# Attention with relative positions: scores placed nine tiles ahead of values, one value tile and one score tile in turn

**Trace summary.** One profiled execution on the slowest core, in us unless ns is written; L12 is line 12 of the kernel. 1 busy time (PEld: TensorE's weight loads), 2 busy tenths in 40 slices (PEclk: granted clock), 3 DMA queues, 4 the chain that ended last, 5 costly groups with the idle time before them and its releaser, 6 DMA issues. The chain is left out here.

```text
span 4816.0 us, 215103 instructions
## 1 busy us (share of the span) xinstructions
PE 3308.5 (69%) x90020; PEld 2761.2 (57%) x90020; DVE 3129.4 (65%) x3712; ACT 2298.9 (48%) x2601; POOL 815.8 (17%) x1300
## 2 busy tenths in 40 slices
PE   4766645037778777677878767788877677777822
PEld 2333423036777776567777656777776567777722
DVE  4655532957777767777776677777676777676722
ACT  1112211235565555565655556655555655555610
POOL 0112232101111111121111111211111211111120
PEclk9887767568899999889999988999998889999966
DMA  5663112153333333333333333333333333333333
GB/s 97 155 166 94 54 50 94 46 173 106 105 99 100 100 100 101 106 97 98 98 97 101 100 104 105 101 100 100 99 104 101 97 101 96 98 102 104 86 108 113
DMA packets 570162, 488.27 MB, mean 101 GB/s; under 512 B 204598, under 2 KB 437295, under 8 KB 568837
## 3 DMA queue, kind: packets, MB, share of 16 engines
q1 hardware_dynamic: 525958, 449.27, 34.1%
q0 software_dynamic: 38912, 19.01, 1.6%
q10 hardware_dynamic: 4224, 4.19, 0.2%
HBM read 397.16 MB, written 77.23 MB: 99 GB/s over the span
## 5 line engine op out<-in xcount | busy, mean ns | idle before, releaser
L1267 DVE TENSOR_TENSOR mxr<-mxr,slots 128x1024 f32<-128x1024 f32 x896 | 1096.9, 1224 | 683.3 <-ACT slots L1188 667.2
L1188 ACT ACTIVATE slots<-spp 128x1024 f32<-128x1024 f32 x1024 | 1039.3, 1023 | 861.7 <-PE spp L981 856.4
L1192 ACT ACTIVATE slots<-slots 128x1024 f32<-128x1024 f32 x1024 | 1060.2, 1051 | 194.5 <-DVE slots L1278 189.9
L1278 DVE TENSOR_TENSOR slots<-slots,mb 128x1024 f32<-128x1024 f32 x960 | 1138.7, 1220 | 12.9 <-ACT slots L1188 12.9
L1248 POOL DMA_DIRECT2D relative_sums<-rsum x1024 | 576.7, 563 | 3116.3 <-DVE rsum L1299 2974.4
L981 PE MATMUL spp<-qst,kt 102*128 102x64 bf16 x16384 | 714.4, 198 | 423.6 <-DMA kt<-in_sel 220.7
L981 PEld LDWEIGHTS spp<-qst,kt 102*128 102x128 bf16 x16384 | 589.3, 101 | 561.1 <-issue 424.7
L990 PE MATMUL spp<-qbd,tks 128*128 128x64 f16 x23040 | 829.3, 196 | 45.2 <-issue 44.3
L1021 PE MATMUL ro<-tvs,slots 128*32 128x64 f32 x30720 | 618.3, 231 | 282.8 <-issue 166.5
L1029 PE MATMUL pvps<-slots,vt 128*17 128x128 f32 x16384 | 680.6, 291 | 184.4 <-issue 176.4
L990 PEld LDWEIGHTS spp<-qbd,tks 128*128 128x128 f16 x23040 | 772.3, 100 | 56.6 <-issue 55.2
(11 more groups left out here) (169 smaller groups left out, 2332.7 us busy)
## 6 DMA issues: line engine op xcount, KB each, us to landing
kt<-k_parts SPq DMA_DIRECT2D x1024, 192.0 KB
vt<-v_rows SPq DMA_DIRECT2D x1024, 68.0 KB, 2.3
qbd<-q_pair SPq DMA_DIRECT2D x128, 256.0 KB
kt<-in_sel SPq DMA_DIRECT2D x1024, 12.0 KB
relative_sums<-rsum POOLq DMA_DIRECT2D x1024, 4.0 KB, 2.2
v_rows<-vs SPq DMA_DIRECT2D x48, 272.0 KB, 3.6
q_parts<-part SPq DMA_DIRECT2D x96, 128.0 KB, 2.0
k_parts<-part SPq DMA_DIRECT2D x96, 128.0 KB, 2.0
```

Source lines behind the costliest of these rows:

```text
L1188: nc.scalar.activation(slot(g2, SCORE[m]), spp[:, m % 2], ACT.Copy).then_inc(S["stored"], 1)
L1192: nc.scalar.activation(slot(g2, USE[m]), slot(g2, USE[m]), ACT.Exp).then_inc(S["prob"], 1)
L1267: nc.vector.tensor_tensor(mx[:], mx[:], slot(g2, SCORE[m]), ALU.max).then_inc(S["mxd"], 1)
L1278: nc.vector.tensor_tensor(tile, tile, mb[:], ALU.subtract).then_inc(S["sub"], 1)
```

**Old kernel.**

| what | value |
|---|---|
| median of 3 runs | 4816.64 us (4815.19 to 4833.71) |
| the profiled execution | 4817.72 us, its span 4816.0 us |
| PE busy | 3308.5 us (69%) |
| VectorE (DVE) busy | 3129.4 us (65%) |
| ScalarE (ACT) busy | 2298.9 us (48%) |
| GpSimd (POOL) busy | 815.8 us (17%) |
| DMA | 488.27 MB, mean 101 GB/s |

**Reference program.**

```
def _L0_attn_ref(x, Wq, bq, Wk, bk, Wv, bv, Wo, bo, relative_k, relative_v):
    ...
    rel_pos = jnp.arange(L)[None, :] - jnp.arange(L)[:, None] + (MAX_LEN - 1)
    rel_k = relative_k[rel_pos]
    rel_v = relative_v[rel_pos]
    scale = 1.0 / np.sqrt(dk).astype(np.float32)
    scores = jnp.einsum('bhld,bhrd->bhlr', Q, K) * scale
    scores = scores + jnp.einsum('bhld,lrd->bhlr', Q, rel_k)
    attn = jax.nn.softmax(scores, axis=-1)
    out = jnp.einsum('bhlr,bhrd->bhld', attn, V)
    out = out + jnp.einsum('bhlr,lrd->bhld', attn, rel_v)
    out = out.transpose(0, 2, 1, 3).reshape(B, L, D)
    return out @ Wo.T + bo
...
x = L0_attn_x
xn = _layernorm(x, axis=-1)
s = _L0_attn_ref(xn, ...)
g = _silu(_L0_ffn_ref(xn, ...))
x = x + s * g
return x
```

**Modification.** The score of a tile is made nine tiles ahead of the values, across the borders of groups, in a fixed sequence of 16 steps for each group: one value tile, then one score tile. NX, the number of spare slots, rises from 3 to 9. ScalarE and VectorE follow the same steps: ScalarE stores one tile of scores and then does the exp for the tile three steps on, VectorE subtracts the tile four steps on and then takes one running maximum. The maximum of the next group is turned, reduced and spread in steps 8 and 9, and copied out at the start of step 11, into one of two buffers. It is spread by transposes in place of matmuls. ScalarE copies the relative sums (`ro`) out of PSUM, and VectorE combines them from that copy. Key tiles are loaded three tiles ahead of their scores. The table of relative values leaves out columns that repeat, two tiles change places in the order, and semaphores of the last phase are merged.

```diff
@@ -38,8 +38,8 @@
 BAND, HI, LO = 0, 1, 2
 
 
-USE = [0, 3, 1, 4, 2, 5, -1, 6, -2, 7, -3, 8, 9, -4, -5, -6]
-NX = 3
+USE = [0, 3, 1, 4, 2, 5, -1, 6, -2, 7, -3, 8, -4, 9, -5, -6]
+NX = 9
 LAST = USE[-NX:]
 SCORE = LAST + USE[:-NX]
...
+TVA, TVB = 132, 510
...
+KEY_LEAD, SUB_LEAD, EXP_LEAD = 3, 4, 3
...
-    mb = sb("mb", [P, 2, 16, HH, 4])
+    mb = sb("mb", [P, 2, 2, 16, HH, 4])
...
+    ros = sb("ros", [P, 8, 4, DK])
...
+    def score_step(gg, j):
+
+        return (gg + 1, j + NX) if j + NX < NI else (gg + 2, j + NX - NI)
...
         if m == 0:
-            pe.wait_ge(S["rsum"], START + gg * 4)
+            pe.wait_ge(S["rov"], START + gg)
             pe.wait_ge(S["pvs"], START + gg)
...
-                last = nc.tensor.matmul(tps[:, c, :], mcol[:, c:c + 1].to_broadcast([P, P]), cst[:, C_ID:C_ID + P],
-                                        start=True, stop=True)
+                last = nc.tensor.transpose(tps[:, c, :], mcol[:, c:c + 1].to_broadcast([P, P]), cst[:, C_ID:C_ID + P])
...
+            def body(gg, g2, ahead):
+                for j in range(NI):
+                    if j == 0 and ahead == 2:
                         sp.wait_ge(S["scored"], START + (gg + 1) * NI)
                         load_q(gg + 2, g2)
-
-            def body(gg, g2, ahead):
-                for m in range(HEAD, NI):
-                    load_tile(gg, m, ahead)
-                if ahead:
-                    head(gg + 1, 1 - g2, ahead - 1)
-
-            HEAD = 7
+                    load_value(gg, gg % NI, j)
+                    p = j + NX + KEY_LEAD
+                    if ahead and p < NI:
+                        load_key(gg + 1, (gg + 1) % NI, p, START + (gg + 1) * NI + p + 1 - NK)
+                    elif ahead == 2:
+                        load_key(gg + 2, (gg + 2) % NI, p - NI, START + (gg + 2) * NI + p - NI + 1 - NK)
...
+            def step(gg, g2, j, ahead):
+                g, m = score_step(gg, j)
+                if j + NX < NI and ahead:
+                    scores(pe, g, g % NI, 1 - g2, m)
+                elif j + NX >= NI and ahead == 2:
+                    scores(pe, g, g % NI, g2, m)
+
             def body(gg, g2, ahead):
-                i, g, j2 = gg % NI, gg + 1, 1 - g2
-                for m in range(0, NI - 4, 2):
-                    values(pe, gg, i, g2, m)
-                    values(pe, gg, i, g2, m + 1)
-                    if ahead:
-                        scores(pe, g, g % NI, j2, m + 2)
-                        scores(pe, g, g % NI, j2, m + 3)
-                values(pe, gg, i, g2, NI - 4)
-                if ahead:
-                    scores(pe, g, g % NI, j2, NI - 2)
-                    scores(pe, g, g % NI, j2, NI - 1)
-                values(pe, gg, i, g2, NI - 3)
-                if ahead:
-                    turn_max(pe, g)
-                values(pe, gg, i, g2, NI - 2)
-                if ahead:
-                    spread_max(pe, g)
-                if ahead == 2:
-
-                    scores(pe, gg + 2, (gg + 2) % NI, g2, 0)
-                values(pe, gg, i, g2, NI - 1)
-                if ahead == 2:
-                    scores(pe, gg + 2, (gg + 2) % NI, g2, 1)
+                for j in range(NI):
+                    values(pe, gg, gg % NI, g2, j)
+                    if ahead and j == NI - NX + 1:
+                        turn_max(pe, gg + 1)
+                    if j:
+                        step(gg, g2, j - 1, ahead)
+                    if ahead and j == NI - NX + 2:
+                        spread_max(pe, gg + 1)
+                step(gg, g2, NI - 1, ahead)
                 turn_sums(pe, gg, ahead)
 
             for m in range(NI):
                 scores(pe, 0, 0, 0, m)
             turn_max(pe, 0)
             spread_max(pe, 0)
-            scores(pe, 1, 1, 1, 0)
-            scores(pe, 1, 1, 1, 1)
+            for m in range(NX):
+                scores(pe, 1, 1, 1, m)
             over_groups(pe, body)
 
         @block.scalar
         def _(act):
             def store_scores(g, g2, m, used):
                 act.wait_ge(S["scored"], START + g * NI + m + 1)
-                act.wait_ge(S["used"], START + used)
+                if used is not None:
+                    act.wait_ge(S["used"], START + used)
                 nc.scalar.activation(slot(g2, SCORE[m]), spp[:, m % 2], ACT.Copy).then_inc(S["stored"], 1)
 
             def exps(gg, g2, m):
                 act.wait_ge(S["sub"], START + gg * NI + m + 1)
                 nc.scalar.activation(slot(g2, USE[m]), slot(g2, USE[m]), ACT.Exp).then_inc(S["prob"], 1)
 
-            def max_out(g):
-                act.wait_ge(S["sub"], START + g * NI)
+            def max_out(g, g2):
+                if not isinstance(g, int) or g:
+                    act.wait_ge(S["sub"], START + (g - 1) * NI)
                 for half in range(2):
                     act.wait_ge(S["mbp"], START + g * 2 + half + 1)
-                    nc.scalar.activation(mb[:, half].rearrange("p b h l -> p (b h l)"),
+                    nc.scalar.activation(mb[:, g2, half].rearrange("p b h l -> p (b h l)"),
                                          tps[:, 4 * half:4 * half + 4].rearrange("p c l -> p (c l)"), ACT.Copy).then_inc(S["mb"], 1)
 
             def sums_out(gg):
                 act.wait_ge(S["used"], START + (gg + 1) * NI)
+                act.wait_ge(S["rsum"], START + gg * 4)
+                nc.scalar.activation(ros[:], ro[:], ACT.Copy).then_inc(S["rov"], 1)
                 act.wait_ge(S["pvq"], START + gg)
                 nc.scalar.activation(pvs[:], pvp[:], ACT.Copy).then_inc(S["pvs"], 1)
 
@@ -1209,33 +1202,29 @@
                 nc.scalar.activation(pvt[:], tps[:, 0:2].rearrange("p q l -> p (q l)"), ACT.Copy).then_inc(S["pvt"], 1)
 
             def body(gg, g2, ahead):
-                exps(gg, g2, 1)
-                for m in range(NI - NX):
-                    if m == 0:
-                        exps(gg, g2, 2)
-                        exps(gg, g2, 3)
-                    if m + 4 < NI - 1:
-                        exps(gg, g2, m + 4)
-                    if ahead:
-
-                        k = SCORE[m]
-                        store_scores(gg + 1, 1 - g2, m, gg * NI + (m + 1 - NX if k in LAST else USE.index(k) + 1))
-                if ahead:
-                    for m in range(NI - NX, NI):
-                        store_scores(gg + 1, 1 - g2, m, gg * NI + USE.index(SCORE[m]) + 1)
-                exps(gg, g2, NI - 1)
-                if ahead:
-                    max_out(gg + 1)
-                sums_out(gg)
-                if ahead:
-                    exps(gg + 1, 1 - g2, 0)
+                for j in range(NI):
+                    if j == NI - 2:
+                        sums_out(gg)
+                    if ahead and j == NI - NX + 4:
+                        max_out(gg + 1, 1 - g2)
+                    if ahead and j + NX < NI:
+                        store_scores(gg + 1, 1 - g2, j + NX, gg * NI + j + 1)
+                    elif ahead == 2 and j + NX >= NI:
+                        store_scores(gg + 2, g2, j + NX - NI, gg * NI + j + 1)
+                    if j + EXP_LEAD < NI:
+                        exps(gg, g2, j + EXP_LEAD)
+                    elif ahead:
+                        exps(gg + 1, 1 - g2, j + EXP_LEAD - NI)
                 sums_turned(gg)
 
             act.wait_ge(S["split"], START + 3)
             for m in range(NI):
-                store_scores(0, 0, m, 0)
-            max_out(0)
-            exps(0, 0, 0)
+                store_scores(0, 0, m, None)
+            max_out(0, 0)
+            for m in range(NX):
+                store_scores(1, 1, m, None)
+                if m < EXP_LEAD:
+                    exps(0, 0, m)
...
             def subtract(gg, g2, m):
                 tile = slot(g2, USE[m])
                 if m == 0:
-
-                    dve.wait_ge(S["mb"], START + gg * 2 + 1)
-                    nc.vector.tensor_tensor(tile[:, 0], tile[:, 0], mb[:, 0], ALU.subtract)
                     dve.wait_ge(S["mb"], START + gg * 2 + 2)
-                    nc.vector.tensor_tensor(tile[:, 1], tile[:, 1], mb[:, 1], ALU.subtract).then_inc(S["sub"], 1)
-                else:
-                    nc.vector.tensor_tensor(tile, tile, mb[:], ALU.subtract).then_inc(S["sub"], 1)
+                nc.vector.tensor_tensor(tile, tile, mb[:, g2], ALU.subtract).then_inc(S["sub"], 1)
 
             def query_max(g):
                 for half in range(2):
@@ -1291,38 +1275,31 @@
 
             def relative_out(gg):
 
-                dve.wait_ge(S["used"], START + (gg + 1) * NI)
+                dve.wait_ge(S["rov"], START + gg + 1)
                 dve.wait_ge(S["outfree"], START + gg)
-                nc.vector.tensor_scalar(rsum[:], ro[:, :, 0, :], own[:, 0:1], None, ALU.mult).then_inc(S["rsum"], 1)
+                nc.vector.tensor_scalar(rsum[:], ros[:, :, 0, :], own[:, 0:1], None, ALU.mult).then_inc(S["rsum"], 1)
                 for j in range(1, 4):
```

(111 more changed lines are left out.)

**Estimate beforehand.** PE's work was taken to bound a group at about 46 us, 9.5 less; over 62 groups some 590 us, less about 20, took 4817 to about 4250 us. The range ran from near 4050 us to half the gain lost.

**After the run.** New time over old: 0.9606, so faster.

The kernel after the change takes 4629.24 us (median of 4 runs, 4624.87 to 4645.12) against 4819.3 us before (median of 4 runs as well): a ratio of 0.9606 with a 95% interval of 0.9576 to 0.9637. It is faster by 190 us, not by the 570 us that were forecast, and the time lies outside the range.

The account below looks back on a forecast made before the run.

Parts of the forecast that it names:

- the 570 us that were forecast: Whole kernel: 9.5 us less a group over 62 groups, some 590 us, less about 20 us; 4817 to about 4250 us.
- most of VectorE's 13.5 us of waiting in a group should go: Attention, near a group's end: most of DVE's waits for stores and the spread maximum, 13.5 us a group, should vanish.
- Turning, spreading and issue gaps bring PE to its 42.8 us: Attention group: these add to eight value and score pairs, 36.4 us, to make PE's busy 42.8 us.
- The group of 46 us: Attention: a group should take about 46 us instead of 55.6, 9.5 us less, with PE bounding it.
- The maximum in mid-group: Maximum moved amid the previous group's values, where DVE and ACT have tiles in hand; most of 13.5 us should go.
- Spreading by transposes saves half: Spreading the maximum by transposes may save about half of 80.9 / 36 = 2.2 us a group.
- More hand-offs between values and scores, and a wait for the last maximum in step 8: Attention group: sixteen hand-offs become thirty-two and a short wait stays in step 8; together a 4 to 5 us cost.
- The ramp: Attention's start and end: seven more score tiles before first values and less overlap at the end cost about 20 us.
- The way to the slower side: Attention: per-tile waits among engines, issue gaps and step 8 could cost 16 us a group, ending near 4900; no chance given.
- the 12% that were forecast: Whole kernel: the forecast saving as a share of its time, from 4817 us to about 4250 us.

**Why the prediction was wrong in its size.**

The main cause: of some 13 us in which PE stood still in a group of the kernel before, only 5.4 were waits for other engines or loads, which the change could remove. The larger part, 7.8 us, was spent waiting for instructions, which PE got in blocks of 256, one about every 4 us (every 4.16 us in the mean before, 3.95 after). The change left the number of blocks at 13.5 a group. So PE's waits for other engines and loads fell from 5.4 to 1.5 us a group, 1.3 us of that came back as waits for instructions, and the group went from 56.1 to 53.4 us. Over some 60 groups that makes 164 of the 190 us; an earlier start (17 us) and shorter last groups (15 us) make up the rest, with small losses between.

Point by point:

- **That most of VectorE's 13.5 us of waiting in a group should go: this step failed first.** It took the idle time of VectorE for time that PE could win. VectorE waited for stored scores, ScalarE stored them late because PE delivered them late, and this hardly changed: VectorE's waits for stored scores and for the spread maximum, 486.5 us of the 2000 before, are 477.1 after, 12.9 us a group. With half of the work in VectorE's running maxima left out, 7 us a group, the kernel after took 4619.64 us, the same time. The time to look at was PE's own: of some 13 us a group in which it stood still, only 5.4 were put down to another engine or a load.
- **"Turning, spreading and issue gaps bring PE to its 42.8 us": wrong.** The 42.8 us a group are PE's busy time; the waits called "issue" lie outside of it and were 7.8 us a group before and 9.1 after. They are waits for instructions: 97% of the stops inside a tile end 1.10 to 1.75 us after a 16 KB packet of the instruction queue. Two changes to the kernel after tell supply from work: with half the columns in the value products, which took 81 us off PE's busy time in 1600 us and left the instructions, it took 4599.91 us; with half as many matmuls of twice the columns in the relative value products, it took 4303.03 us. A third run left PE's work as it was and only made its loop turn sixteen times less often: 48 blocks fewer, 4485.8 us. The Trainium skill, "Runtime: NRT & Kernel Launch", section "Instruction fetch mechanics", says that instructions come in blocks of 16 KiB, 256 instructions, on a DMA queue of the sequencer's own; the trace agrees (859 packets, 14.07 MB, the middle distance of the stops 256 instructions). That section of the Trainium skill calls the cost of crossing a block mostly hidden; here the measurement decides, with 241.5 us of stops between weight loads within a tile in 1600 us.
- **The group of 46 us** was therefore put 7 us too low. It took PE's work as the bound (eight pairs of tiles at 4.55 us), and PE's work was indeed of that size, 4.75 us a pair where PE runs undisturbed. But a block took some 3.9 us from restart to restart where PE had used it up (1.5 us to the next packet, 1.0 for the packet, 1.4 to the restart), which for 13.5 blocks comes to about 53 us, and a group took 53.4.
- **The maximum in mid-group: right.** PE's wait for the last maximum before turning it fell from 38.5 to 18.9 us in 1600 us, and the first subtraction no longer waits to speak of.
- **Spreading by transposes saves half: right**, 80.9 to 41.3 us in 2000 us of busy time, of little use while instructions mostly set the pace of a group.
- **More hand-offs between values and scores, and a wait for the last maximum in step 8, put together at 4 to 5 us a group: too much.** The idle time of weight loads at changes between score and value products went from 2.9 to 4.3 us a group, and the wait for the last maximum is 0.6.
- **The ramp (seven more score tiles ahead of the first values, and less overlap at the end), put at 20 us more: wrong in sign.** The first group did close later, 93.3 us after the first score instead of 86.6. But the table of relative values is smaller and lands 7 us sooner, a term that the prediction left out, and the last two groups are 15 us shorter. That the phases ahead ended 9 us earlier was luck.
- **The way to the slower side**, a microsecond a step from tighter waits between engines, did not come: ScalarE and VectorE both have room, and PE's waits for them and for loads fell from 5.4 to 1.5 us a group.

Easing the supply of instructions shows some more of the change's worth. With half the matmuls in the relative value products, kernel against kernel, the change makes the time 5.3% shorter instead of 3.9%; with PE's loop over four groups, 4.7%. That is far from the 12% that were forecast, so the larger part of the miss is the idle time of VectorE read as a gain. Neither edit removes the bound: with half the matmuls, PE still waits some 3 us a group for instructions, so what the change would be worth without any such wait is not shown. What bounds the kernel with fewer matmuls was not settled: waits for the last maximum, for a value load and at the loop's turn stand side by side there.

**What to carry to other kernels.**

Read the gain from the waits of the engine that bounds the stretch, by who released it; the idle time of the others is a shadow of it. A wait called "issue" inside a group of matmuls that has no semaphore in it is worth setting beside the packets of the instruction queue: where both come at one pace, count instructions, not columns, make matmuls fewer and larger, and let a loop run longer before it turns. In this kernel the longer loop gave 143 us, and fewer, larger matmuls in one product (which, as they were run, give other sums) 326 us, where the new sequence of the whole stage gave 190.

**What the runs showed of the hardware.**

- PE took one block of 256 instructions about every 4 us over the 1600 us (half of the intervals after the change lie between 3.65 and 4.27 us), with the next packet started about 1.5 us after PE restarted on a block, some 1.0 us for the packet, and a restart about 1.4 us after its end.
- Instructions that are branched over are fetched and paid for: two groups together with 2036 matmuls took 104.9 and 106.4 us, two with 3076 took 105.2 to 108.6, and all of these pairs fetched 27 blocks.
- A turn of PE's loop costs 7 to 9 us in the kernel after: a group with one took 57.0 us, one without 49.7, and taking 16 of them away saved 143 us in all, with three fetched blocks fewer for each. The section "Instruction fetch mechanics" of the Trainium skill's "Runtime: NRT & Kernel Launch" says that a taken branch to a block that is not held makes the engine wait for a fetch; the trace agrees, with 3.83 and 1.85 us of standing still at one turn.
